# Layer 2's attention scores gathered and masked in batches of 16 chunks instead of 32, with 80 projection products ahead of the first chunk instead of 160

**Profiler page.** How to read it: one execution, slowest core, us unless ns; L and a number is a source line. 1 busy time by engine, 2 the same in 40 slices (tenths; PEclk the granted TensorE clock), 3 DMA queues, 4 the chain that set the end, 5 groups by cost and what they waited for, 6 DMA issues and landing times. The chain is left out here.

```text
span 3636.8 us, 50381 instructions
## 1 busy us (share of the span) xinstructions
PE 2878.4 (79%) x13830; PEld 2236.4 (61%) x13830; DVE 2475.1 (68%) x5359; ACT 1583.5 (44%) x3067; POOL 1699.0 (47%) x1481
## 2 busy tenths in 40 slices
PE   4999699999799951111498988999999969569997
PEld 4888444444477940000377766888888858458886
DVE  8557699999767300000377778999999978557775
ACT  3565433333362500000133335777777745146664
POOL 2788566666547257777200003444444423024343
PEclk9999899999899565555699999999999979779999
DMA  4333899999502100000000005877778855179997
GB/s 169 108 91 96 285 349 341 346 346 340 191 1 115 48 8 2 8 7 2 7 24 24 18 24 173 261 261 259 262 260 261 259 186 186 44 257 290 292 296 208
DMA packets 193611, 609.63 MB, mean 168 GB/s; under 512 B 41979, under 2 KB 51570, under 8 KB 189758
## 3 DMA queue, kind: packets, MB, share of 16 engines
q0 software_dynamic: 135040, 429.23, 37.4%
q1 hardware_dynamic: 58430, 178.63, 13.9%
HBM read 522.69 MB, written 84.86 MB: 167 GB/s over the span
## 5 line engine op out<-in xcount | busy, mean ns | idle before, releaser
L649 POOL DMA_INDIRECT g_rows<-z_rows,edge_src x704 | 716.3, 1017 | 1007.4 <-SPq L1304 456.2
L1086 POOL DMA_INDIRECT shared<-el_rows,edge_src x352 | 355.5, 1010 | 175.2 <-issue 110.4
L1271 DVE TENSOR_REDUCE t_largest<-t_masked 128x4 f32<-128x512 f32 x352 | 232.3, 686 | 242.3 <-remote 173.8
L690 ACT ACTIVATE g_scaled_hi<-g_rows,edge_weight_sorted 128x1024 fp32r<-128x1024 f32 x176 | 202.7, 1152 | 359.5 <-DMA g_rows<-z_rows,edge_src 352.0
L704 PE MATMUL g_sums<-g_rows,g_share 128*128 128x512 f32 x704 | 332.1, 594 | 23.3 <-DMA g_rows<-z_rows,edge_src 23.3
L1416 PE MATMUL g_sums<-g_rows,g_share 128*128 128x256 f32 x1408 | 348.5, 390 | 0.0
L321 POOL DMA_INDIRECT edge_list<-payload,row_i x196 | 260.3, 1328 | 124.6 <-issue 117.3
L1151 PE MATMUL t_masked<-t_never,t_apart 128*128 128x512 f32 x352 | 150.8, 428 | 202.7 <-issue 149.4
L1368 ACT ACTIVATE g_scaled_hi<-g_rows,g_factor 128x256 fp32r<-128x256 f32 x704 | 299.9, 496 | 7.3 <-DMA g_rows<-z_rows,edge_src 1.7
L1492 DVE SCALAR_TENSOR_TENSOR g_scaled_lo<-g_rows,g_factor,g_scaled_hi 128x256 fp32r<-128x256 f32 x704 | 293.5, 479 | 1.2 <-issue 0.9
L1416 PEld LDWEIGHTS g_sums<-g_rows,g_share 128*128 128x128 f32 x1408 | 255.3, 191 | 27.8
(11 more groups left out here) (390 smaller groups left out, 7907.3 us busy)
## 6 DMA issues: line engine op xcount, KB each, us to landing
e_raw<-in_L_ffn_rw_dram SPq DMA_DIRECT2D x56, 1024.0 KB
g_rows<-z_rows,edge_src POOLq DMA_INDIRECT x704
z_rows<-z_zout SPq DMA_DIRECT2D x20, 512.0 KB
x_rows<-x_all SPq DMA_DIRECT2D x20, 512.0 KB, 2.6
z_rows<-t_zout SPq DMA_DIRECT2D x20, 512.0 KB
s_x<-x_rows SPq DMA_DIRECT2D x20, 512.0 KB, 6.7
xn_rows<-s_rows SPq DMA_DIRECT2D x10, 1024.0 KB, 4.8
z_x<-in_x_dram SPq DMA_DIRECT2D x19, 512.0 KB
```

The lines of the kernel that those rows point to most:

```text
L649: pool.indirect_dma_start(out=r.rows[:, slot, :], out_offset=None, in_=table, in_offset=bass.IndirectOffsetOnAxis(ap=g.src[:, i * GT + q:i ...
L1086: pool.indirect_dma_start(out=g.edge_el[:, n, :], out_offset=None, in_=g.el, in_offset=bass.IndirectOffsetOnAxis(ap=g.src[:, n:n + 1], axi ...
L1271: v.tensor_reduce(largest[:, q, :], masked[:, n % 3, :].rearrange("p (h n) -> p h n", h=HEADS), AX.X, ALU.max).then_inc(taken, 1)
```

**Old kernel.**

| what | before |
|---|---|
| time, median of 3 runs | 3647.97 us (3631.8 to 3653.07) |
| profiled execution's own time | 3638.61 us |
| its span in the trace | 3636.8 us |
| mean granted TensorE clock | 0.884 |
| PE busy, whole span | 2878.4 us (79%) |
| DVE busy | 2475.1 us (68%) |
| ACT busy | 1583.5 us (44%) |
| POOL busy | 1699.0 us (47%) |
| maximum of a chunk, DVE L1271 | 352, mean 686 ns |
| the two mask matmuls and the products in the fast stretch, PE | one starts about every 0.23 us |

**Computes.**

```python
x = x + _L0_gnn_ref(_layernorm(x), L0_gnn_W, edge_weight, src, dst)
x = x + _L0_ffn_ref(...)
x = x + _L1_gnn_ref(_layernorm(x), L1_gnn_W, L1_gnn_a_l, L1_gnn_a_r, src, dst)
x = x + _L1_ffn_ref(...)

def _L1_gnn_ref(h, W, a_l, a_r, src, dst):      # h (2500, 1024), W (4, 1024, 256), E = 40000
    z = jnp.einsum('ni,hif->nhf', h, W)
    el = jnp.einsum('nhf,hf->nh', z, a_l)
    er = jnp.einsum('nhf,hf->nh', z, a_r)
    e = jax.nn.leaky_relu(el[src] + er[dst], 0.2)
    m = jax.ops.segment_max(e, dst, num_segments=N)
    ex = jnp.exp(e - m[dst])
    s = jax.ops.segment_sum(ex, dst, num_segments=N)
    alpha = ex / s[dst]
    return jax.ops.segment_sum(alpha[:, :, None] * z[src], dst, num_segments=N).reshape(N, 1024)
```

**Change tried.**

`BATCHES` holds the sizes of the batches: 21 of 16 chunks, then two of 8. `BATCH_AT` is the first chunk of each batch, `BATCH_OF` the batch of each chunk. 80 products stand ahead of chunk 0, and the others are spread over chunks 0 to 343.

```diff
@@ -37,10 +37,13 @@
 PG = (N_NODES * TOPK + EXPERTS * (GT * P - 1)) // (GT * P)
 PG += PG % 2
 PT = PG * GT
-BATCH = 32
-NB = NE // BATCH
+BATCH = 16
+BATCHES = (BATCH,) * (NE // BATCH - 1) + (BATCH // 2, BATCH // 2)
+NB = len(BATCHES)
+BATCH_AT = tuple(sum(BATCHES[:b]) for b in range(NB))
+BATCH_OF = tuple(b for b in range(NB) for _ in range(BATCHES[b]))
 PRODUCTS = 6 * KD
-Z_FIRST = 160
+Z_FIRST = 80
 FIRST_NORM = ((0, 3, 0), (3, 7, 2), (7, 13, 6), (13, 20, 12))
 FIRST_STATS = {0: (3, 4), 1: (5, 6), 2: (7, 8), 3: (9, 10), 4: (11,), 5: (12,), 6: (13, 14), 7: (15,), 8: (16,),
                9: (17,), 10: (18,), 11: (19,)}
@@ -1016,7 +1019,7 @@
 def attention_turns():
 
     left = NT * PRODUCTS - Z_FIRST
-    spread = NE - BATCH // 2
+    spread = NE - BATCHES[-1]
     done = Z_FIRST
     yield None, range(0, Z_FIRST)
     for n in range(NE):
@@ -1086,7 +1089,7 @@
                 pool.indirect_dma_start(
                     out=g.edge_el[:, n, :], out_offset=None, in_=g.el,
                     in_offset=bass.IndirectOffsetOnAxis(ap=g.src[:, n:n + 1], axis=0),
-                ).then_inc(el_in[n // BATCH], 16)
+                ).then_inc(el_in[BATCH_OF[n]], 16)
 
         @block.tensor
         def _(pe):
@@ -1143,22 +1146,22 @@
                 tr.then_inc(rows_turned, 1)
 
             def mask_chunk(n):
-                b = n // BATCH
-                if n % BATCH == 0:
+                b = BATCH_OF[n]
+                if n == BATCH_AT[b]:
                     pe.wait_ge(rows_ready, b + 1)
                 pe.wait_ge(apart_ready, n + 1)
                 at_least(pe, taken, n - 2)
                 t.matmul(masked[:, n % 3, :], apart[:, n % 8, :], never[:].rearrange("p h n -> p (h n)"),
                          start=True, stop=False)
-                t.matmul(masked[:, n % 3, :], pick[:, n % BATCH:n % BATCH + 1].to_broadcast([P, P]), el_rows[:, b % 2, :], start=False, stop=True).then_inc(masked_ready, 1)
+                t.matmul(masked[:, n % 3, :], pick[:, n - BATCH_AT[b]:n - BATCH_AT[b] + 1].to_broadcast([P, P]), el_rows[:, b % 2, :], start=False, stop=True).then_inc(masked_ready, 1)
 
             pe.wait_ge(w_low, KD)
             pe.wait_ge(pick_ready, 1)
             turn_tile(0, NT)
             for n, products in attention_turns():
                 if n is not None:
-                    if n % BATCH == 0:
-                        turn_rows(n // BATCH)
+                    if n == BATCH_AT[BATCH_OF[n]]:
+                        turn_rows(BATCH_OF[n])
                     mask_chunk(n)
                 for j in products:
                     z_product(j)
@@ -1202,7 +1205,7 @@
 
             def rows(b):
                 act.wait_ge(rows_turned, b + 1)
-                at_least(act, masked_ready, BATCH * (b - 1))
+                at_least(act, masked_ready, BATCH_AT[b - 1] if b else 0)
                 s.copy(el_rows[0:2 * BATCH, b % 2, :], row_bank[0:2 * BATCH, :]).then_inc(rows_ready, 1)
 
             act.wait_ge(pick_ready, 1)
@@ -1213,8 +1216,8 @@
                     for i in range(ahead):
                         set_apart(i)
                 else:
-                    if n % BATCH == 0:
-                        rows(n // BATCH)
+                    if n == BATCH_AT[BATCH_OF[n]]:
+                        rows(BATCH_OF[n])
                     if n + ahead < NE:
                         set_apart(n + ahead)
                 for j in products:
@@ -1258,11 +1261,12 @@
                                     ALU.add).then_inc(scores_kept, 1)
 
             def parts(b):
-                dve.wait_ge(el_in[b], 16 * BATCH)
+                size = BATCHES[b]
+                dve.wait_ge(el_in[b], 16 * size)
                 at_least(dve, rows_turned, b - 1)
-                whole = g.edge_el[:, b * BATCH:(b + 1) * BATCH, :].rearrange("p n h -> p h n")
-                st.link(v.tensor_copy(el_parts[:, b % 2, :, 0, :], whole))
-                v.tensor_tensor(el_parts[:, b % 2, :, 1, :], whole, el_parts[:, b % 2, :, 0, :].bitcast(F32),
+                whole = g.edge_el[:, BATCH_AT[b]:BATCH_AT[b] + size, :].rearrange("p n h -> p h n")
+                st.link(v.tensor_copy(el_parts[:, b % 2, :, 0, 0:size], whole))
+                v.tensor_tensor(el_parts[:, b % 2, :, 1, 0:size], whole, el_parts[:, b % 2, :, 0, 0:size].bitcast(F32),
                                 ALU.subtract).then_inc(parts_ready, 1)
 
             def take(n):
@@ -1280,8 +1284,8 @@
             low(0, NT)
             for n, products in attention_turns():
                 if n is not None:
-                    if n % BATCH == 0:
-                        parts(n // BATCH)
+                    if n == BATCH_AT[BATCH_OF[n]]:
+                        parts(BATCH_OF[n])
                     take(n)
                 for j in products:
                     if j % PRODUCTS == PRODUCTS // 2:
```

**Estimate beforehand.** The prediction took the gathers' slow feed of TensorE, then TensorE itself, to bound the attention stage. Boundaries +32, tail about -4 and one slow-stretch boundary +2 us gave +30 us: 3678 us, range 3655 to 3702.

**Effect.** Run time went up by 1.0%.

| what | before | after |
|---|---|---|
| time, median of 10 runs each | 3642.68 us (3631.8 to 3653.07) | 3680.39 us (3670.17 to 3695.3) |
| ratio to before, 95% interval | | 1.0102 (1.0082 to 1.0121) |
| span of the profiled execution | 3636.8 us | 3682.4 us |
| first small gather to first gather of the next stage | 922.1 us | 964.2 us |

The change makes the kernel 37.7 us slower, 1.0%. The last row is read from two lines of each trace: the small gathers' first start, and the start of the first large gather, which waits for the end of the attention block. The stage grew by 42.1 us, so the whole loss lies in it.

The account below looks back on a forecast made before the run.

Parts of the forecast that it names:

- What limits: Attention stage after the small gathers: TensorE is the limit, and each batch boundary drains it; 3.2 us lost at chunk 320.
- The size of a boundary, 2.9 us, times 11 more: Batch boundaries after the gathers: 21 instead of 10, each taken at 2.9 us with half batches, +32 us.
- Starting chunks earlier during the gathers gains nothing: During the 352 small gathers: mask matmuls replace projection matmuls at the same feed rate, so nothing is gained.
- The +2 us that the forecast put on one more boundary during the gathers: Slow stretch of the small gathers: boundaries at chunks 0 and 16 fall there, before only that at 0; +2 us.
- The tail of chunks behind the last product, 8 fewer, -4 us: End of the attention block: products spread over 8 more chunks, so 8 fewer tail chunks at VectorE's pace; about -4 us.
- The sum of +30 us: Attention stage: boundaries +32, tail about -4 and slow-stretch boundary +2 us, all on the path to the next stage.

**Why the prediction was right, with one term missing and two mis-sized.**

The main cause of the measured outcome is this: halving the batches doubles the boundaries that TensorE meets after the gathers, 10 to 21, and at each it starts no product and no mask for about 3.3 us, while VectorE finishes the last chunk's maximum and splits the next batch's scores, TensorE turns them and ScalarE copies them; behind most of them it then runs at the lower clock for a few us. With all 23 batches kept and that preparation issued a few chunks ahead, the kernel took 3607.8 us instead of 3680.4.

- **What limits.** It was said that TensorE limits the stretch behind the gathers and that a boundary drains it. Right: without the drains the time fell by 73 us, and TensorE's waits for VectorE's maximum shrank with the change, from 13.3 to 10.4 us, where a limit in VectorE would have kept or raised them.
- **The size of a boundary, 2.9 us, times 11 more.** The sum came out: the pauses grew from 36.4 to 68.8 us, 32.4 us against the 32 forecast. That is partly luck, because two errors cancel. A boundary costs 3.3 us after the change and not 2.9, since some are of about 5 us, where VectorE first splits a tile of the projection's input and clears a row block. And the forecast took a boundary to be 0.3 us cheaper with the smaller batches but did not take that off the ten already there: their mean fell from 3.6 to 3.3 us. Eleven times 3.28 less ten times 0.36 gives the 32.4.
- **Starting chunks earlier during the gathers gains nothing.** Right for batches of 32: with only the product count changed the kernel took 3639.8 us against 3641.6, though the first chunk came 254 us earlier. As was said, about as many matmuls were left when the last gather started: 1,589 before and 1,594 after the change, without the scores' transposes. The slow pace at which TensorE starts its instructions during the gathers outlasts that start by some 20 us. With batches of 16 the earlier start is worth more than the one boundary that was counted for it: the smaller batches alone took 3698.1 us, the whole change 3680.4. In the traces 8.8 us of those 18 lie in the attention stage, 6.7 of them in pauses, with 21 boundaries of 3.3 us instead of 22 of 3.4. Another 6.5 us lie in the trace behind the stage, where the kernels are the same; the rest was not located. The +2 us that the forecast put on one more boundary during the gathers is not seen as such: first to last gather start took 466.2 us against 464.9.
- **The tail of chunks behind the last product, 8 fewer, -4 us.** The sign is right, the size too small. From the last product to the last mask the trace has 13.1 us for 16 chunks before and 8.6 for 8 after, but those 8.6 hold a boundary, which is already counted among the 21. Where the batches are prepared ahead and no pause lies in it, the tail takes 13.1 us with 16 chunks and 5.8 with 8: -7.3 us.
- **The missing step is the clock.** The sum of +30 us priced only the time in which TensorE stands still. The granted clock in the 360 us behind the gathers fell from 0.96 to 0.93, and matmuls 0.43 us apart instead of 0.23 cost 12.8 us more. With idle time at the boundaries filled by matmuls of no use, the clock went back to 1.00 and the median fell by 16 us to 3664.3. The rows chosen for the forecast showed one boundary, at 2177 us, behind which the clock happened to stay up; 5 of the 10 before had a slowed stretch behind them, about 1 us a boundary, and a look at the others would have priced it.

So the forecast rise was 8 us short of the measured 37.7. The median of 3680 lay close to the forecast 3678 partly because the kernel before came out at 3642.7 in ten runs, 5 us below the three-run median that the sum started from. The pieces read from spacings, +32.4, +12.8 and -7.3, sum to 37.9 us against 42.1 us for the stage in the traces and 37.7 in the medians. Of the 4 us between, 1.3 are the gathers; the others were not located.

The Trainium skill bears on the clock: "TensorE: Matmul & The Clock Gate", section "A second HAM failure mode: psum-queue depth-cycling", describes a kernel in which short idle times between groups of matmuls come often enough that the clock swings between its half and its full level, and the throughput pays for it. The traces here agree: 16 of 21 boundaries had a slowed stretch behind them, and none had once the idle time was removed.

**What to carry to other kernels.**

A batch boundary at which each engine in an in-order chain prepares the next batch only when the old one is finished costs the whole chain's latency; count the boundaries that fall where the consumer is the limit before making batches smaller. If the buffers are already double, issuing the preparation a few items ahead removes the cost: here it gave 34 us under the tuned kernel with small batches and 43 us with the large ones, while moving the start of the work gave nothing with the large ones. Price an idle time of TensorE with what the clock does behind it, over several such places and not one.

**What the runs showed of the hardware.**

- The lower clock follows idle time at the boundaries rather than the number of matmuls: 210 matmuls whose results are thrown away made the kernel 16 us faster by its median and the attention stage 24.6 us shorter in the trace. Behind a boundary, mostly of about 3 us with an idle time of about 2 us ahead of the transposes and one of 0.66 us behind them, up to 13 matmuls in a row started at the 1.2 GHz spacing, over 1.7 to 5.6 us, before the clock rose again. The length of a pause does not tell which boundary is followed by the lower clock: it fell behind one of 2.6 us and stayed at 1.00 behind one of 3.7. What tells them apart was not found.
- While GpSimd issued its 352 small gathers, TensorE, VectorE and ScalarE all crept. Maxima of successive chunks started 13.8 us apart on average (the first 25 from 1423.4 to 1753.4 us in the run with only the product count changed), against 1.2 us behind the gathers (the last 344 in 425.6 us in the kernel before). From 1320 to 1420 us, in the kernel before, 36 matmuls were recorded on TensorE, and the DMA engines moved only 2 GB/s. The trace puts TensorE's idle time there down to nothing that it shows, and in each trace it ended some 20 us after the last gather's start; what holds the instructions back was not tried.
